# Leaving out the waits that other waits of the same engine imply, in a five-engine pipelined kernel

## The diff under test

In some fifty functions a wait is taken out where another wait of the same engine, in the same function or earlier in its list, already implies it. Where several stay, the one whose producer comes last stands last. Some waits that are implied only while the pipeline is full stay for the first or the last items alone. No buffer, no operation and no order of work is changed. The core of the diff, with one or two functions of each engine:

```diff
             def load(n):
                 after(sp, x1_ready, n - NX)
-                after(sp, xh_ready, n - NX)
 ...
             def outer_even(n, u):
                 after(pool, v_copied, n)
-                after(pool, kv_hi_ready, n - 1)
                 after(pool, kv_lo_ready, n - 1)
 ...
             def gelu(n, f):
                 after(act, hid_done[f], n)
-                if f == 0:
-                    for h in range(2):
-                        after(act, proc_done[h], n - 1)
 ...
             def qkv_evict(n, u):
                 after(act, qkv_done, n)
-                after(act, kv_built, n - 2)
-                after(act, own_ready, n - 2)
-                after(act, prod_ready[UN - 1], n - 2)
-                if n >= 2:
-                    loaded(act, prev_loaded, n - 2, 2)
 ...
             def hidden(n):
-                after(pe, slT_hi_ready, n)
                 after(pe, slT_lo_ready, n)
 ...
                 for f in range(FJ):
-                    if f == 1:
-                        after(pe, gelu_ready[FJ - 1], n - 1)
-                    elif f > 1:
+                    if f > 1:
                         after(pe, gelu_ready[f - 2], n)
 ...
             def project(n):
-                after(pe, xT_hi_ready, n)
                 after(pe, xT_lo_ready, n)
 ...
                     if c == 1:
                         after(pe, attT_ready, n - 2)
-                        after(pe, v_copied, n - 1)
-                        after(pe, prod_ready[1], n - 2)
 ...
             def part_transpose(n):
                 after(pe, part_ready, n)
                 after(pe, v_copied, n + 3)
-                after(pe, prod_ready[UN - 1], n + 1)
 ...
             def attention_out(n):
-                after(pe, v_copied, n + 2)
-                after(pe, attT_ready, n)
-                if n == 0:
+
+                if n >= NB - 2:
+                    after(pe, attT_ready, n)
+                if n == 0:
+                    after(pe, v_copied, 2)
+                    after(pe, attT_ready, 0)
 ...
             def cumulate(n, k):
                 if k == 0:
-                    after(pe, kv_hi_ready, n)
+                    if n == 0:
+                        after(pe, v_copied, 1)
                     after(pe, kv_lo_ready, n)
                     after(pe, tok_ready, n - 2)
-                    after(pe, v_copied, n + 1)
                 elif k == 1:
                     after(pe, x1_ready, n - 1)
-                    after(pe, v_copied, n + 1)
 ...
             def process(n, tiles):
-                for f in range(FJ):
-                    after(pe, gelu_ready[f], n)
+
+                if tiles[0] == 2:
+                    after(pe, gelu_ready[FJ - 1], n)
 ...
             def mixture(n, u):
-                after(pe, proc_ready, n)
-                after(pe, comb_ready, n)
-                after(pe, slots_ready, n + 1)
-                after(pe, res_ready, n - 1)
+
+
+                if n == NB - 1:
+                    after(pe, proc_ready, n)
+                    after(pe, comb_ready, n)
+                    after(pe, res_ready, n - 1)
 ...
             def attention(n, u):
-                for k in range(UN):
-                    after(dve, prod_ready[k], n)
-
-                after(dve, xnT_hi_ready, n - 1)
+                after(dve, prod_ready[UN - 1], n)
+
                 after(dve, xnT_lo_ready, n - 1)
-                after(dve, v_copied, n + 1)
                 dve.tensor_reduce(ND.rearrange("p c f h -> p c (f h)"),
```

More of the change, by code:

```diff
@@ L236, in shift_odd @@
                 after(sp, v_copied, n)
-                after(sp, kv_built, n - 2)
                 for p0, p1 in ((0, ODD), (ODD, P - 1)):
@@ L283, in x_rstd_of @@
                 after(pool, x_stats, n)
-                after(pool, xh_ready, n - 1)
                 pool.tensor_scalar(x_ve[:, :], x_mv[n % NX][:, :, 1], EPS_LN, 1.0, ALU.add, ALU.mult).then_inc(x_var, 1)
@@ L287, in x_rstd_of @@
                 pool.tensor_tensor(x_rs[:, :], x_ve[:, :], minus_half[:, 0:NC], ALU.pow).then_inc(x_rstd, 1)
-                after(pool, x1_var, n - NX)
                 pool.tensor_scalar(neg_m[n % NX][:, :], x_mv[n % NX][:, :, 0], -1.0 / ROOT_DIM, 0.0,
@@ L316, in sums_low @@
                 after(pool, kv_hi_ready, n)
-                after(pool, cum_done[UN - 1], n - 1)
                 pool.tensor_tensor(kv_lo[:, :], kv[:, :], kv_hi[:, :].bitcast(F32), ALU.subtract)\
@@ L328, in own_value @@
                 after(pool, own_den, n)
-                after(pool, own_added, n - 2)
                 pool.tensor_tensor(own[u][:, 0:HD, :],
@@ L349, in own_product @@
             def own_product(n, u):
-                after(pool, qk_exp, n)
-                after(pool, own_den, n - 1)
                 pool.tensor_tensor(qk_own[:, :], E[u][:, 1, 0:DIM], E[u][:, 1, DIM:2 * DIM], ALU.mult)\
@@ L362, in outer_odd @@
                 loaded(pool, prev_loaded, n, 2)
-                after(pool, kv_built, n - 1)
                 outer(kv_prev[:, :], prev[u][:, 0:DIM], prev[u][:, DIM:2 * DIM]).then_inc(kv_odd, 1)
@@ L414, in xT_high @@
                 after(act, xT_done, n)
-                after(act, qkv_done, n - 1)
                 act.activation(xT_hi[:, :], WB[:, 0, 0:SEQ], ACT.Copy, bias=1.0).then_inc(xT_hi_ready, 1)
@@ L419, in attT_copy @@
                 after(act, att_T, n)
-                after(act, wo_done, n - 1)
                 copy(attT[:, :], WB[:, 1, 0:SEQ]).then_inc(attT_ready, 1)
@@ L424, in y_squares @@
                 after(act, wo_done, n)
-                after(act, y_rstd, n - 1)
                 for c in range(NC):
@@ L433, in x1_squares @@
                 after(act, x_neg, n)
-                after(act, x1_floor, n - 1)
                 for c in range(NC):
@@ L441, in o_squares @@
                 after(act, mix_done, n)
-                after(act, o_rstd, n - 1)
                 for c in range(NC):
@@ L460, in proc_copy @@
                     after(act, proc_done[h], n)
-                after(act, mix_done, n - 1)
                 copy(proc[:, :, 0:DIM], PR).then_inc(proc_ready, 1)
@@ L466, in dispatch_exp @@
                 after(act, part_ready, n)
-                after(act, dispT_done[NC - 1], n - 1)
                 for j in range(SJ):
@@ L473, in dispatch_copy @@
                 after(act, dispT_done[0], n)
-                after(act, slots_done, n - 1)
                 for c in range(NC):
@@ L480, in combine_exp @@
                 after(act, lb_shifted, n)
-                after(act, mix_done, n - 2)
                 for g in range(2):
@@ L487, in slT_high @@
                 after(act, slT_done, n)
-                after(act, hid_done[FJ - 1], n - 1)
                 copy(slT_hi[:, :], HB[:, 0, :]).then_inc(slT_hi_ready, 1)
@@ L492, in xnT_high @@
                 after(act, xnT_done, n)
-                after(act, lb_done, n - 1)
                 copy(xnT_hi[:, :], WB[:, 1, 0:SEQ]).then_inc(xnT_hi_ready, 1)
@@ L652, in logits @@
             def logits(n):
-                after(pe, xnT_hi_ready, n)
                 after(pe, xnT_lo_ready, n)
@@ L668, in dispatch_transpose @@
                     if c == 0:
-                        after(pe, slots_ready, n - 1)
                         after(pe, res_ready, n - 2)
@@ L675, in subtract_max @@
             def subtract_max(n):
-                after(pe, tok_ready, n)
-                after(pe, disp_exp, n)
+                if n >= NB - 2:
+                    after(pe, tok_ready, n)
                 for g in range(2):
@@ L777, in x_statistics @@
                 loaded(dve, x_loaded, n)
-                after(dve, x_var, n - 1)
-                after(dve, xn_ready, n - NX)
                 for c in range(NC):
@@ L789, in x_normalise @@
                 after(dve, x_rstd, n)
-                after(dve, xT_done, n - 1)
                 for c in range(NC):
@@ L895, in xT_low @@
                 after(dve, xT_hi_ready, n)
-                after(dve, qkv_done, n - 1)
                 dve.scalar_tensor_tensor(out=xT_lo[:, :], in0=WB[:, 0, 0:SEQ], scalar=1.0,
@@ L902, in multiply @@
                 after(dve, cum_done[k], n)
-                after(dve, summed, n - 2)
                 d0, d1 = UNITS[k]
@@ L913, in own_sum @@
                 after(dve, qk_own_ready, n)
-                after(dve, own_ready, n - 2)
-                after(dve, own_added, n - 2)
                 dve.tensor_reduce(own[u][:, HD, :], qk_own[:, :].rearrange("p (h e) -> p h e", e=HD), AX.X, ALU.add)\
@@ L935, in attention @@
                 after(dve, den_ready, n)
-                after(dve, att_T, n - 1)
                 dve.tensor_tensor(att[:, :, :].rearrange("p c (d h) -> p c d h", h=NH), ND[:, :, 0:HD, :],
@@ L950, in x1_normalise @@
                 after(dve, x1_rstd, n)
-                after(dve, slots_done, n - 2)
                 for c in range(NC):
@@ L958, in xnT_low @@
                 after(dve, xnT_hi_ready, n)
-                after(dve, lb_done, n - 1)
```

(6 more changed lines are left out.)

## What the kernel has to compute

```python
# attention, 16 heads of 8
q, k, v = heads(n @ Wq.T + bq), heads(n @ Wk.T + bk), heads(n @ Wv.T + bv)   # n = layernorm(x)
q, k = exp(q), exp(k)
kv = cumsum(k[..., :, None] * v[..., None, :], axis=1)
k1 = cumsum(k, axis=1)
att = einsum('zsD,zsDd->zsd', q, kv) / sum(q * k1, -1)
x = x + layernorm(join(att) @ Wo.T + bo)
# slots: 8 experts of 64 slots, hidden size 512
xn = rms_norm(layernorm(x), gamma_x)
logits = xn @ rms_norm(slot_embeds, gamma_slot)
slots = softmax(logits over experts).T @ xn
processed = gelu(slots @ w1) @ w2
x = x + layernorm(softmax(logits over all slots) @ processed)
```

## Baseline

| | before |
|---|---|
| median of 3 runs (lowest, highest) | 649.88 us (646.66, 650.04) |
| the profiled execution's own time | 648.46 us |
| span of its records | 646.7 us |
| TensorE matmul / weight load busy | 592 us (92%) / 521 us (80%) |
| VectorE / ScalarE / GpSimd busy | 480 (74%) / 445 (69%) / 489 us (76%) |
| TensorE on the chain that ended last | 81% |
| mean granted TensorE clock | 0.994 |
| instructions | 12,987 |

### One profiled run, no edit

The page is one execution under the profiler, slowest core; times in us unless marked ns, Lnnn a source line. Parts: engine busy times, 40 slices in busy tenths (PEclk is TensorE's granted clock), DMA queues, the critical chain, the costliest instruction groups (busy, mean ns, idle before and its releaser), DMA issues.

```text
span 646.7 us, 12987 instructions
## 1 busy us (share of the span) xinstructions
PE 591.8 (92%) x4136; PEld 520.5 (80%) x4136; DVE 480.2 (74%) x929; ACT 444.8 (69%) x1065; POOL 488.9 (76%) x501
## 2 busy tenths in 40 slices
PE   2446899999999999999999999999999999999886
PEld 1235788889888888889888888889888888888875
DVE  6877778777778778777778778777778778767521
ACT  3224777777777777777777777777777777777755
POOL 4998788888888888888888888888888888873100
PEclk9998999999999999999999999999999999999989
DMA  3000000000000000000000000000000000000000
GB/s 105 9 13 12 17 10 17 26 26 26 26 26 17 26 10 26 26 26 25 26 26 18 26 10 24 27 26 26 26 26 16 26 10 26 17 26 9 9 10 17
DMA packets 16838, 14.44 MB, mean 22 GB/s; under 512 B 2850, under 2 KB 16644, under 8 KB 16772
## 3 DMA queue, kind: packets, MB, share of 16 engines
q1 hardware_dynamic: 14708, 12.76, 6.6%
q10 hardware_dynamic: 2064, 0.86, 0.5%
HBM read 5.25 MB, written 4.19 MB: 15 GB/s over the span
## 4 chain that ended last, share of the span: by engine, by line
PE 81%; DVE 6%; POOL 5%; issue 4%; ACT 2%; DMA 0%; SPq 0%; DVEq 0%; POOLq 0%; ACTq 0%
PE HB L710 16%; PE LA L692 9%; PE LA L721 9%; PE HB L562 6%; PE LA L672 5%; PE HB L564 4%; PE HB L563 4%; PE WB L642 3%; DVE WB L926 3%; PE HB L700 3%; PE WB L643 3%; PE WB L562 3%; PE LB L681 2%; PE WB L625 2%; PE WB L591 2%
## 5 line engine op out<-in xcount | busy, mean ns | idle before, releaser
L710 PE MATMUL HB<-w_c,hid 128*128 128x128 f32 x1024 | 125.5, 277 | 0.8 <-ACT hid L411 0.8
L710 PEld LDWEIGHTS HB<-w_c,hid 128*128 128x128 f32 x1024 | 122.0, 193 | 1.2 <-issue 1.2
L411 ACT ACTIVATE hid<-HB 128x512 f32<-128x512 f32 x128 | 76.5, 598 | 31.8 <-PE HB L564 28.4
L906 DVE TENSOR_TENSOR prod<-WB,E 128x1024 f32<-128x1024 f32 (+1 forms) x96 | 90.7, 944 | 6.4 <-PE WB L643 5.8
L310 POOL TENSOR_TENSOR kv<-E 128x1024 f32<-128x1024 f32 x32 | 68.5, 2141 | 31.4 <-ACT E L404 31.2
L926 DVE TENSOR_REDUCE WB<-prod 128x288 f32<-128x2304 f32 x32 | 81.9, 2561 | 7.6 <-DVE xnT_lo L892 7.2
L318 POOL TENSOR_TENSOR kv_lo<-kv,kv_hi 128x1152 fp32r<-128x1152 f32 x32 | 85.2, 2662 | 0.0
L371 POOL TENSOR_TENSOR kv<-kv,kv_prev 128x1024 f32<-128x1024 f32 x32 | 76.5, 2390 | 0.0
L310 POOL TENSOR_TENSOR kv_prev<-prev 128x1024 f32<-128x1024 f32 x32 | 68.3, 2133 | 0.1
L692 PE MATMUL LA<-xn,disp 128*128 128x129 f32 x512 | 62.5, 275 | 0.9 <-ACT disp L404 0.9
L721 PE MATMUL LA<-proc,comb 128*128 128x129 f32 x512 | 62.5, 275 | 0.7 <-ACT proc L404 0.7
(11 more groups left out here) (134 smaller groups left out, 1506.3 us busy)
## 6 DMA issues: line engine op xcount, KB each, us to landing
X<-in_L_attn_x_dram SPq DMA_DIRECT2D x32, 128.0 KB, 2.1
out_dram<-res SPq DMA_DIRECT2D x32, 128.0 KB, 1.9
prev<-E SPq DMA_DIRECT2D x32, 112.0 KB, 2.1
w_in<-in_L_ffn_w_dram ACTq DMA_DIRECT2D x2, 256.0 KB, 4.5
prev<-E SPq DMA_DIRECT2D x32, 15.0 KB, 2.0
se_in<-n_L_ffn_slot_embeds_dram ACTq DMA_DIRECT2D x1, 256.0 KB, 3.9
w_in<-in_L_attn_Wq_dram SPq DMA_DIRECT2D x1, 64.0 KB, 2.4
w_in<-in_L_attn_Wk_dram SPq DMA_DIRECT2D x1, 64.0 KB, 2.2
```

The lines of the kernel that those rows point to most:

```text
L411: act.activation(hid[:, f, :], HB[:, f % 2, :], ACT.Gelu).then_inc(gelu_ready[f], 1)
L710: last = pe.matmul(PR[:, j, :], hid[:, f, j * P:(j + 1) * P], w2_c[:, f, :], start=(f == 0), stop=(f == FJ - 1))
L906: dve.tensor_tensor(prod[u][:, :, d0 * DIM:d1 * DIM].rearrange("p c (d f) -> p c d f", d=g), WB[:, k % 2, 0:g * DIM].rearrange("p (o d f) ...
```

## Measured

Change in run time: -1.1%.

The changed kernel took 642.25 us (median of 4 runs, 639.21 to 642.55) beside 648.95 us for the kernel before in the same comparison: a ratio of 0.9891, interval 0.9848 to 0.9933, so 1.1% faster.

A forecast was written before the change was run, and what follows sets the result against it. TensorE was taken to set the steady time, with 1.5 us idle in a step of about 18.2 us. Terms of 0.23, 0.12 and 0.05 us gave 0.40 us a step, 13 us over 32 steps, booked as 11: 639 us, range 628 to 648.

The forecast's parts named there:

- Most removed waits: All engine queues: a met wait costs nothing where the queue has run ahead of its work; worth nothing.
- The chain through VectorE: Reduction over 2304 elements, 0.23 us behind xnT_lo: half to go, 0.12 us a step, reaching attention transpose and projection.
- The waits that rest on issue: TensorE weight loads at cumulation, hidden layer and projection, 0.69 us a step idle: a third to go, 0.23 us.
- The cumulation's third: First cumulation matmul, 7.8 us idle in 25 steps, four waits to two: a third of that to go.
- the third for the hidden layer and the projection: Their loads stood idle 4.6 and 4.9 us in 25 steps, each drops one wait: a third to go.
- Gelu: Gelu, which feeds the hidden layer, loses two of three waits: 0.05 us a step.
- The way to no gain: Issue stalls are data latency, met waits passed while engines worked: time stays 649 us; chance within 0.5% 0.15.

## Looking back

### Why the prediction had the right direction and too large a sum

The main cause: of some 1,400 wait instructions that the change takes out, those of two functions make the time. In the first cumulation matmul of TensorE and in the reduction over 2304 elements of VectorE, one wait instruction with met waits stood in the queue behind the wait that ends last. Each cost about 0.1 us, on the path that sets the length of a step, in nearly every one of 32 steps. Putting back all waits ahead of these two instructions, with all others left out, took 648.5 us, a ratio of 0.9991 (0.9978 to 1.0004) to the kernel before; moving one wait of each ahead, with none removed, took 640.4 us, a ratio of 0.9878. The change itself took 642.25 us, a ratio of 0.9891 (0.9848 to 0.9933). So it is the place of a wait instruction in the queue that counts, where the prediction counted how many waits a function loses.

- **Most removed waits were said to be worth nothing, as the queue passes them while the engine works.** Right: 1,324 of the 1,417 wait instructions left out gave 0.1%, with no effect inside the interval.
- **The chain through VectorE was to give 0.12 us a step, half of a gap of 0.23 us ahead of the reduction.** Right in place and size: the gap fell from 0.243 to 0.109 us, and the attention transpose, 3.8 us further down the chain, started 0.137 us earlier in the step (6.969 against 7.106 us behind the combine product). The size was luck, though: the half was a guess from six waits of which two stay, and with all six kept and one moved in the source the gap fell to 0.140 us too.
- **The waits that rest on issue were to give a third, 0.23 us a step, at the cumulation, the hidden layer and the projection.** This step failed in 0.13 of the 0.23 us; it added idle times that lie on one path. The cumulation's third, 7.8 / 25 / 3 = 0.10 us, came: its gap fell by 0.10 us, and by 0.11 us when one of its waits was only moved. Of the third for the hidden layer and the projection, (4.9 + 4.6) / 25 / 3 = 0.13 us, nothing reached the step: with one wait moved in each of the two functions these two stood idle as long as before (5.0 and 4.8 us in 460 us), and the step was 17.97 us, 0.04 us from the changed kernel's. (Further down their functions the projection lost two more waits and the hidden layer one, which the prediction did not count.) The hidden layer's first matmul did start 0.09 us earlier, but TensorE then waited for the attention transpose's input, which comes down the VectorE chain. With the waits put back ahead of the cumulation matmul and the reduction alone, the hidden layer kept 0.08 us of its lead, and the transpose started at 7.110 us, where it had been. The projection's start came 0.09 us sooner there too, and the product behind it no sooner (8.608 against 8.612 us). The changed kernel's timeline shows what holds it: the projection's second half starts as ScalarE's copy of the transposed attention ends (309.25 + 0.39 = 309.64, load at 309.68).

```profile
309.25 0.39 ACT L394 ACTIVATE attT<-WB 128x256 f32<-128x256 f32 x1 [0.42 <-PE WB L558]
...
309.68 0.19 PEld L533 LDWEIGHTS WB<-wqkv_hi,xT_hi 128*128 128x128 f32 x1
```

- **Gelu was to give 0.05 us a step.** It gave nothing: the hidden layer's waits for it were 14.6 us (49 waits) in 460 us before and 15.3 us (52 waits) after, 0.3 us each.
- **The sum was 0.40 us a step, 13 us in all, and 11 us with a deduction; 639 us were forecast, with 628 to 648.** Measured were 0.24 us a step, which the two gaps fill, and 7.0 us from the first combine product to the last. The time of 642.25 us lies in the range.
- **The way to no gain was that the waits called issue are the latency of data.** A small part of it holds. At the cumulation the load starts only behind VectorE's maxima, but of 0.31 us of idle time before, 0.09 us lay ahead of their end and 0.22 us behind it (means of 28 steps); in the changed kernel it was 0.08 and 0.12 us of 0.20. At the projection 0.11 of 0.19 us lay behind the end of the low part of xT, and 0.07 of 0.12 us after the change. The change acted on what stood between the data and the work.

The fill hid some of the gain in the profiled execution. The granted clock was 0.50 between 40 and 60 us, the lower level of 1.2 GHz, where the profile before had 0.98, with nearly the same matmul time ahead of it (12.5 of 40 us in both):

```profile
40.00:60.00 20.00, 11.27 (x42) 8.22 (x41) 13.35 (x20) 8.41 (x20) 16.36 (x16) 0.98 0.05 13
```

The changed kernel's first combine product came at 86.6 us, 0.8 us later than before. Two variants of it with 0.95 and 0.96 in that stretch, one with two waits put back and one with two pairs of waits swapped, had theirs at 84.4. Nothing shows the lower clock to be the change's doing: mean clocks from 0.968 to 0.997 turned up among the runs of the kernel before as well.

The Trainium skill says in Perfetto Trace Analysis, Identifying Dependency Chains, that an instruction that waits for several engines may have EventSemaphore instructions inserted ahead of it that hold the further conditions. The built programs here agree: 2,050 such instructions before and 633 after, a difference of 1,417. The Trainium skill, in Advanced Engine Details and Errata, Network/Comms, puts the reading of a semaphore's value by a sequencer on this chip at 50 to 100 ns. The 0.10 to 0.11 us by which each gap fell, when one wait instruction went from behind the wait that ends last to ahead of it, lie at the upper end of that or just above; no run shows that such a reading is what the time consists of.

### What to carry to other kernels

Count the wait instructions that stand in the queue behind the wait that ends last, and only where that engine, or the chain that it feeds, sets the time: the 1,324 others of this kernel gave 0.1%, which is not clear of zero. Look at the built program for this. Here the wait written first rode on the instruction itself and the others went ahead of it, so the one that ends last belongs first in the source. The change had written it last; swapping two lines in two functions took another 0.07 us out of a step of 17.93 us, about 0.4%. The times, 637.7 against 642.25 us, differ by 0.7%, but the granted clocks of their runs differ too. Do not add up idle times of one engine along a step; shorten one, and see which wait behind it grows.

### What the runs showed of the hardware that was not expected

- A separate wait instruction whose waits are all met cost 0.10 us behind the wait that ends last, the releasing one, on VectorE (0.243 to 0.140 us) and 0.11 on TensorE (0.225 to 0.119 us). A releasing wait that rides on the instruction left 0.038 us on VectorE, and 0.057 us from VectorE's end to TensorE's load.
- With one wait instruction ahead of the matmul, the gap was 0.12 us where it held the releasing wait alone and 0.074 us where it held that and a met one. The number of instructions is the same. A pair is not quicker as such: where the releasing wait stood first in it, in the kernel before with two waits moved, the gap was 0.119 us. The same holds on VectorE: 0.096 us with the releasing wait second in its pair, 0.140 us with it first, 0.109 us alone. The instruction behind it held other waits in these kernels, so the order within the pair is not shown to be the cause, and this stays open.
